# Correlation products and odd output products in other buffers, the correlation in swapped PSUM banks, and weight conversions moved within a group

**Profiler page.** How to read it: one execution, slowest core, us unless ns; L and a number is a source line. 1 busy time by engine, 2 the same in 40 slices (tenths; PEclk the granted TensorE clock), 3 DMA queues, 4 the chain that set the end, 5 groups by cost and what they waited for, 6 DMA issues and landing times. The chain is left out here.

```text
span 3573.3 us, 39189 instructions
## 1 busy us (share of the span) xinstructions
PE 3239.1 (91%) x15104; PEld 1781.9 (50%) x15104; DVE 1834.3 (51%) x2621; ACT 1130.7 (32%) x1784; POOL 1643.6 (46%) x760
## 2 busy tenths in 40 slices
PE   7599999999988888888887599999999999999999
PEld 4355555555545454545554244444444444444444
DVE  4277777777777676767676323232322323232321
ACT  1556556555555454544442101010100101010100
POOL 0677877877868585767672311122211122221111
PEclk9799999999999999899998799999999999999999
DMA  7124233333343434332412731111111111111110
GB/s 313 68 98 147 86 136 131 103 136 120 108 144 111 136 122 136 109 123 89 133 61 94 227 100 59 55 45 49 59 57 59 46 41 54 56 60 56 59 47 25
DMA packets 126457, 344.63 MB, mean 96 GB/s; under 512 B 7744, under 2 KB 24256, under 8 KB 108864
## 3 DMA queue, kind: packets, MB, share of 16 engines
q1 hardware_dynamic: 126272, 341.96, 27.8%
HBM read 253.59 MB, written 88.34 MB: 96 GB/s over the span
## 5 line engine op out<-in xcount | busy, mean ns | idle before, releaser
L1316 PE MATMUL ps<-w_hi,h_hi 128*128 128x512 f16 x2048 | 780.8, 381 | 18.2 <-issue 18.2
L1317 PE MATMUL ps<-w_lo,h_hi 128*128 128x512 f16 x2048 | 780.2, 381 | 0.0
L1318 PE MATMUL ps<-w_hi,h_lo 128*128 128x512 f16 x2048 | 779.6, 381 | 0.0
L1209 POOL TENSOR_TENSOR xt<-xt,vl 128x2048 f32<-128x2048 f32 x32 | 144.1, 4502 | 1017.5 <-DMA xt<-x_scratch 750.6
L898 PE MATMUL ps<-it,cp 128*128 128x256 f32 x1024 | 292.0, 455 | 193.4 <-DVE mhi L1006 185.5
L908 PE MATMUL ps<-op,it 128*128 128x512 f32 x1024 | 446.4, 594 | 16.5 <-DVE op L1016 16.5
L1423 DVE SCALAR_TENSOR_TENSOR xt<-ps,w_back,xt 128x512 f32<-128x512 f32 x128 | 96.0, 750 | 628.0 <-PE ps L1318 626.8
L898 PEld LDWEIGHTS ps<-it,cp 128*128 128x128 f32 x1024 | 236.3, 234 | 252.1 <-DVE mhi L1006 157.4
L840 PE MATMUL ps<-wt,fp 128*128 128x512 f16 x1536 | 339.7, 381 | 6.4 <-DVE wt L981 6.4
L1316 PEld LDWEIGHTS ps<-w_hi,h_hi 128*128 128x128 f16 x2048 | 201.1, 98 | 257.6 <-issue 30.5
L1318 PEld LDWEIGHTS ps<-w_hi,h_lo 128*128 128x128 f16 x2048 | 201.3, 98 | 244.4 <-issue 4.8
(11 more groups left out here) (163 smaller groups left out, 5668.4 us busy)
## 6 DMA issues: line engine op xcount, KB each, us to landing
cg<-ctx SPq DMA_DIRECT2D x32, 1024.0 KB, 5.2
xg<-x SPq DMA_DIRECT2D x32, 1024.0 KB, 7.7
xv<-x SPq DMA_DIRECT2D x32, 1024.0 KB, 5.6
x_scratch<-xv SPq DMA_DIRECT2D x32, 1024.0 KB, 4.4
xt<-x_scratch SPq DMA_DIRECT2D x32, 1024.0 KB, 4.9
out<-xt SPq DMA_DIRECT2D x32, 1024.0 KB, 3.9
xrow<-x SPq DMA_DIRECT2D x24, 1024.0 KB, 4.9
xrow<-w SPq DMA_DIRECT2D x16, 1024.0 KB, 4.9
```

The costliest lines, as they stand in the source:

```text
L1209: nc.gpsimd.tensor_tensor(xt[:, k, :], xt[:, k, :], vl[:, :], ALU.add).then_inc(vl_ok, 1)
L1316: nc.tensor.matmul(ps[:, c, :], h_hi[:, k, i, :], w_hi[:, i, cols], start=(i == 0), stop=False)
L1317: nc.tensor.matmul(ps[:, c, :], h_hi[:, k, i, :], w_lo[:, i, cols], start=False, stop=False)
L1318: last = nc.tensor.matmul(ps[:, c, :], h_lo[:, k, i, :], w_hi[:, i, cols], start=False, stop=(i == KT - 1))
```

**Old kernel.**

| | us |
|---|---|
| median of 3 runs (3580.63 to 3584.15) | 3581.42 |
| the profiled execution | 3575.05 |
| its span | 3573.3 |
| PE matmuls busy in the span | 3239.1 |
| DVE / ACT / POOL busy | 1834.3 / 1130.7 / 1643.6 |

**Task.**

```python
def _autocorrelation(Q, K, V):                    # 8 heads of 256 channels, L = 512
    qf, kf = fft(q, axis=L), fft(k, axis=L)
    corr = ifft(qf * conj(kf)).real
    w, idx = top_k(corr over L, 12)               # int(2 * log(512)) lags per channel
    w = softmax(w)
    out = sum_i w_i * v[min(idx_i + pos, L - 1)]
x = x + _autocorrelation(layernorm(x), ctx, ctx)
n = layernorm(x)
x = x + n @ kernel + bias + LoRA of the batch(n) + shared LoRA(n)
```

**Modification.**

1. **Buffers.** The correlation products go to `eo` and `cr` instead of `mr` and `mi`. The even output products stay in `mr`, `mi`, `mhr`, `mhi`. The odd ones go to `wd` and `mr`, the small ones of them to `cr`. `out_products` becomes `products_even` and `products_odd`, and the waits follow: the even products no longer wait for `corr_sums`.
2. **Banks.** Chunks 0 to 3 of the correlation go to banks 2, 3, 0, 1, and so do the four tiles of `c_spectrum` and `v_spectrum`. The correlation's first two chunks wait for `mr` and `mi` (`oprod` 2) and only the last two for `mhr` and `mhi` (`oprod` 4).
3. **ACT.** `store_spectrum` waits for the even products before `spe` and the odd ones before `spo`, no longer for all before both. `exponentials` stands ahead of `high_of_u`. The second `weights_high` stands after `corr_to_sbuf`, not at the end of the group.
4. **DVE and SP.** The second `weights_rest` stands in `top_lags` ahead of the reciprocal. On SP the second store and the next group's first load stand ahead of the group's x2 store.
5. **The scale.** DVE computes `weight_scales` inside group 16, after `corr_products`; ACT waits for it only at its first conversion. DVE's second loop runs over 2 batches instead of 3, with group 16 to 19 written out.

```diff
@@ SP step
+                        if convert:
+                            store_weights(b, g, 1)
+                            if lead:
+                                sp.wait_ge(s_wst, 32 * piece(b, g, 1) + 32)
+                                load_weights(*ahead(b, g, 1), 0)
                         sp.wait_ge(out_add, 4 * n + 4)
                         sp.dma_start(x2_g[b, :, :, g * GC:(g + 1) * GC], xv[:, :, :]).then_inc(s_st, 16)
...
-                        if convert:
-                            store_weights(b, g, 1)
-                            if lead:
-                                sp.wait_ge(s_wst, 32 * piece(b, g, 1) + 32)
-                                load_weights(*ahead(b, g, 1), 0)
@@ POOL corr_sums, out_sums
-                        nc.gpsimd.tensor_tensor(cp[:, 0::2, :], mr[:, 0::2, :], mr[:, 1::2, :], ALU.add).then_inc(cp_sum, 1)
-                        nc.gpsimd.tensor_tensor(cp[:, 1::2, :], mi[:, 1::2, :], mi[:, 0::2, :], ALU.subtract).then_inc(cp_sum, 1)
+                        nc.gpsimd.tensor_tensor(cp[:, 0::2, :], eo[:, 0::2, :], eo[:, 1::2, :], ALU.add).then_inc(cp_sum, 1)
+                        nc.gpsimd.tensor_tensor(cp[:, 1::2, :], cr[:, 1::2, :], cr[:, 0::2, :], ALU.subtract).then_inc(cp_sum, 1)
...
-                        for h in range(2):
+                        for h, (re, im) in enumerate(((mr, mi), (wd, mr))):
@@ ACT store_spectrum
+                        if later(b, g) and later(b, g - 1):
+                            act.wait_ge(oprod, 8 * m - 12)
                         act.wait_ge(spec, 4 * m + 1)
...
+                        if later(b, g) and later(b, g - 1):
+                            act.wait_ge(oprod, 8 * m - 8)
                         act.wait_ge(spec, 4 * m + 4)
@@ ACT step
                         if lead:
                             corr_to_sbuf(*ahead(b, g, 1))
+                        if convert:
+                            weights_high(b, g, 1)
                         if more:
-                            act.wait_ge(oprod, 8 * n + 8)
                             store_spectrum(*ahead(b, g, 2), 1)
                             store_spectrum(*ahead(b, g, 2), 0)
+                        if lead:
+                            exponentials(*ahead(b, g, 1))
                         if far:
                             high_of_u(*ahead(b, g, 3))
                         if lead:
-                            exponentials(*ahead(b, g, 1))
                             sums_of_top(*ahead(b, g, 1))
                             divide_w(*ahead(b, g, 1))
-                        if convert:
-                            weights_high(b, g, 1)
-                        else:
+                        if not convert:
                             sum_of_weights(b, g)
@@ PE correlation
-                        if later(b, g):
-                            pe.wait_ge(oprod, 8 * m - 4)
-                        else:
+                        if not later(b, g):
                             pe.wait_ge(v_out, 4)
                         for j in range(CT):
+                            if later(b, g):
+                                pe.wait_ge(oprod, 8 * m - (6 if j < 2 else 4))
...
-                                    last = nc.tensor.matmul(ps[:, j, h * HALF:(h + 1) * HALF], cp[:, s, j * P:(j + 1) * P],
+                                    last = nc.tensor.matmul(ps[:, TURN[j], h * HALF:(h + 1) * HALF], cp[:, s, j * P:(j + 1) * P],
@@ DVE
+                    def products_even(b, g):
+                        n, k = GPB * b + g, g % 2
+                        split = "p (a r) c -> p a r c"
+                        both = ps[:, 0:4, :].rearrange(split, a=2)
                         dve.wait_ge(c_out, 4 * n + 4)
+                        if later(b, g):
+                            dve.wait_ge(op_sum, 6 * n)
+                        dve.wait_ge(w_spec, 8 * n + 4)
+                        nc.vector.tensor_tensor(mr[:, :, :].rearrange(split, a=2), both, spe[:, k, :, 0:2, :], ALU.mult).then_inc(oprod, 1)
...
+                        dve.wait_ge(w_spec, 8 * n + 8)
+                        nc.vector.tensor_tensor(wd[:, :, :].rearrange(split, a=2), both, spo[:, k, :, :, :], ALU.mult).then_inc(oprod, 1)
+                        dve.wait_ge(cp_sum, 2 * n + (4 if lead else 2))
+                        nc.vector.tensor_tensor(cr[:, 0, :], ps[:, 5, :], spo[:, k, 1, 1, :], ALU.mult)
+                        nc.vector.tensor_tensor(cr[:, 1, :], ps[:, 5, :], spo[:, k, 1, 0, :], ALU.mult)
+                        dve.wait_ge(op_sum, 6 * n + 1)
+                        nc.vector.tensor_tensor(mr[:, :, :].rearrange(split, a=2), both, spo[:, k, :, ::-1, :], ALU.mult).then_inc(oprod, 1)
...
+                        if convert:
+                            weights_rest(*convert, 1)
                         dve.wait_ge(z_ok, 4 * m + 4)
```

More of the change, by code:

```diff
@@ new lines, in products_even @@
+                        if later(b, g):
+                            dve.wait_ge(op_sum, 6 * n)
+                        dve.wait_ge(w_spec, 8 * n + 4)
+                        nc.vector.tensor_tensor(mr[:, :, :].rearrange(split, a=2), both, spe[:, k, :, 0:2, :], ALU.mult).then_inc(oprod, 1)
+                        nc.vector.tensor_tensor(mi[:, :, :].rearrange(split, a=2), both, spe[:, k, :, 1:3, :], ALU.mult).then_inc(oprod, 1)
+                        nc.vector.tensor_tensor(mhr[:, :, :], ps[:, 0:2, :], spe[:, k, 1, 0:2, :], ALU.mult).then_inc(oprod, 1)
@@ L1072, in _ @@
                     corr_products(0, 0)
-                    top_lags(0, 0)
+                    top_lags(0, 0, None)
                     for g in range(GPB):
@@ L1078, in _ @@
                             step(b, g, True, False)
-                    weight_scales()
-                    with dve.Fori(B // 2, B - 1) as b:
+                    largest_weight()
+                    for g in range(GPB):
+                        step(B // 2, g, True, True, g == 0)
+                    with dve.Fori(B // 2 + 1, B - 1) as b:
                         for g in range(GPB):
```

97 lines of the change are left out of this document (44 added, 53 removed).

**Effect.** The edit saved 7.1% of the run time.

The changed kernel takes **3331.45 us** (median of 4 runs, 3328.88 to 3331.99), against 3582.78 us (3580.63 to 3597.29) for the kernel before beside it: ratio 0.929, 95% interval 0.926 to 0.931. Forecast were 3335 and a range of 3322 to 3400. The profiled execution has a span of 3327.1 us, against 3573.3: 246.2 us less, where the prediction's sum was 246. The sum is right as a whole, and that it is so to 0.4 us is luck: several gains came out larger than forecast, by some 11 us, and two losses larger by as much. Both sides are shown here.

The account below looks back on a forecast made before the run. PE was taken as the bound, losing time waiting at the correlation and in the lowered clock behind it. 85 + 162 - 8 + 7 = 246 us off 3575.05 gave 3329, median 3335 us; range 3322 to 3400.

Parts of the forecast that it names:

- the late piece: Second half: the load of kernel-matrix piece `wc` comes late, holding the products; interval 59.9 us against the first half's 54.5.
- The rival that the clock falls by itself: Correlation: its short matmuls lower the clock, not the gap; 48 us less gain, 3383; chance 0.12.
- the others: Rivals: second piece late, 3380, 0.12; DVE and ACT bound, 3437, 0.07; first half unchanged, 3420, 0.03; slower, 0.03.
- the signs of being wrong: PE waiting at the transposes or at `v_spectrum`, or the second half's interval differing from the first's.
- first half: Correlation interval falls from 54.5 to 49.1 us, by 3.8 of wait and 1.6 of clock: 81 us over 15.
- second half, steady: Correlation interval falls from 59.9 to 49.1 us once the conversions come in time: 162 us over 15.
- group 16: New scale and late first load leave `turn_row` 3.4 us late: 6 us given back, bounds 0 and 9 + 2.
- DVE's loop start: Start of DVE's second loop: one return stalls instead of two; 2 us given back, bounds 0 and 3 x 4.5.
- conversions in DVE's way: DVE's conversions, 1.28 us each, fit inside its cover or its wait for ACT; nothing taken off.
- last group: Final output, which waited 16.5 us for DVE: even products start some 6 us earlier; 7 us gained.
- lost clock: Correlation behind the 3.8 us gap: PEclk 0.80 instead of 1.00, costing 1.6 us a group.
- the slack of 3.3 us: Transposes: PE's output lasts 13.7 us while `wd` takes 10.4, so 3.3 us of delay there is hidden.

Follow-up runs that it names:

- the moves alone: The changed kernel with the old buffers and banks, keeping the new order of conversions, scale, exponentials and SP transfers: 3516.4 us, ratio 0.981 to the kernel before.
- the early load: The changed kernel with the load of the kernel matrix's first piece issued at the start of the block: 3335.0 us.

**Why the prediction was right, and where its terms were off.**

**The reason held.** PE was the bound and two things held it in the correlation block; the gap with the clock behind it (shown by the two kernels that bring it back), and the late piece (shown by the kernel with buffers and banks alone; which of the moves, ACT's order or SP's, brings it in time was not separated). The rival that the clock falls by itself, at 3383, is refuted. None of the others came: ACT's second conversion of a group starts without a wait (1093.68, behind the copies; 0.7 us at most but in the last group), its load having been issued 4.3 us after the start of the correlation (1090.23 and 1085.89), and PE has no wait at `v_spectrum`. The last two copies of the correlation are 1.73 us apart as forecast (538.71, 540.44); the first two stand behind other work of ACT and show nothing. But two of the signs of being wrong did come, both small: PE waited at the transposes (three times 0.8 us, and 6.64 in the last group, where 4.46 were before), and the interval of the second half is 49.2, not 48.8.

**Term by term**, the prediction's number first:

| term | forecast | measured |
|---|---|---|
| first wait | 3.8 | 196.08 - 191.52 = 4.6 |
| first half | 81 | 817.84 - 732.43 = 85.4 |
| second half, steady | 162 | 15 x (59.9 - 48.83) = 166 |
| group 16 | -6 | (61.15 - 48.83) + 2.1 = -14.4 |
| DVE's loop start | -2 | 0 |
| conversions in DVE's way | 0 | -3.1 |
| last group | 7 | 86.66 - 79.55 = 7.1 |
| sum | 246 | 245.6 |

- **The interval was 48.8, not 49.1.** The term "lost clock" was mis-sized: the correlation got 1.8 us shorter (8.86 - 7.07), where I took 1.6 from the pace of two copies. Of the 1.8 the clock is 1.7 (8.86 - 7.17, both behind a gap), which is the reading from PEclk; 0.1 goes with the gap itself.
- **Group 16** is the step that failed. The prediction asked when the load comes and took `turn_row` for 3.4 us late. Of POOL it said only that no wait of PE is released by it. That is true in the steady group; here POOL holds `turn_row`, which holds PE. The trace of before showed the idle time, and I did not look there; POOL's sums ended at 1066.81, only 0.7 us ahead of `turn_row` (1067.50), so there were two late chains and I followed one:

```profile
1049.03 0.38 POOL L625 PARTITION_ALL_REDUCE wtop<-wtop  x1 [6.07 <-DVE wtop L964]
1056.55 2.34 POOL L547 TENSOR_TENSOR qa<-xg 128x1024 f32<-128x1024 f32 x1 [7.14 <-issue]
```

  Before, POOL was through with its own work 5.3 us ahead of DVE's maximum (1042.96 against 1048.25), and started the reduction 0.8 us behind it. After, it is through only 1.4 us ahead (955.02 against 956.45) and starts 6.3 us behind (962.79). So what went on in POOL's 6 to 8 us was hidden by the wait for DVE, and the faster group took that cover away. The kernel that brings the long gap back (waiting for `wd`) shows the cover again: there POOL waits 6.03 us for DVE's maximum and reduces 1.0 us behind it. The 2.1 us in the table are the clock that is missing behind the gap, between the correlations of group 17 and 18 (1036.05 - 985.10 = 50.95, against 48.83).
- **The conversion ahead of the reciprocal** was costed at 1.28 us from the earlier trace rows, inside DVE's wait for ACT. It took 2.9 to 3.1 us in 11 of 16 groups, and PE waited for it in three. DVE in one of the three, its two sums `cr` at the head of `top_lags`, then the conversion; PE behind it; and DVE in a group in which PE did not wait:

```profile
1046.13 2.25 DVE L1035 TENSOR_TENSOR cr<-eo 128x1024 f32<-128x1024 f32 x1
1048.30 3.42 DVE L1036 TENSOR_TENSOR cr<-eo 128x1024 f32<-128x1024 f32 x1
...
1062.22 2.90 DVE L966 SCALAR_TENSOR_TENSOR wc<-wc,w_scale,wch 128x1024 f16<-128x1024 f32 x1
...
1068.55 1.96 PE L883 MATMUL ps<-ident,wd 128*128 128x128 f32 x16 [0.80 <-DVE wd L1061]
```

```profile
1194.52 1.23 DVE L1035 TENSOR_TENSOR cr<-eo 128x1024 f32<-128x1024 f32 x1
1195.66 2.31 DVE L1036 TENSOR_TENSOR cr<-eo 128x1024 f32<-128x1024 f32 x1
...
1208.46 3.07 DVE L966 SCALAR_TENSOR_TENSOR wc<-wc,w_scale,wch 128x1024 f16<-128x1024 f32 x1
```

  Only where the two sums are long as well (5.67 against 3.54 us) is the slack of 3.3 us, on which the prediction counted, used up. PE then waits 0.80 us and the interval is 49.84 (1085.89 - 1036.05): 3 x 1.0 = 3.1 us. The prediction named the transposes as the place where such an excess would show.
- **DVE's loop start**, 2 us, did not appear, on PE or on DVE: the waits of DVE in the block have none without a releaser. The kernel before had two, 4.44 (to 1293.14) and 4.53, with 2.06 us of PE's waiting behind each (at L840), and the buffers alone, with the same loop, 4.11 and 4.99. The changed kernel and the moves alone, whose second loop is one batch shorter, have none, where the prediction still expected one. So these 4 us of PE are part of the second half's gain. Why the last return costs nothing is open.
- **The last group** waits 9.87 us for its output, forecast about 9; its gain is counted from the start of correlation 31 to the first load of the next stage, 1673.92 to 1753.47. That the term fits to 0.1 is luck as well. The output's wait fell by 6.7 us as forecast, and 3.1 came from the correlation's own clock (10.19 to 7.07), which the term didn't have; against that stand a new wait of 2.96 us at the output before it and 2.2 more at the transposes, which it didn't have either.

**What to carry to other kernels.**

Read a wait back through every engine that feeds the one named, at each place that is unlike the steady group: a one-off reduction on an engine with slack cost more here than the transfer beside it. Two parts that shorten the same wait are priced together: alone these gave 118 and 65 us, done together 238 to 251. A gap on PE of 1.7 us cost 2.0 us a group, hardly more than its length; one of nearly 4 us cost 5.8, half as much again, in all but a few groups. So here a gap didn't have to be closed altogether to win the clock back; between these two lengths nothing was measured.

**What the runs showed of the hardware that was not expected.**

- **POOL around a reduction over partitions.** The instruction shows 0.38 us; with it go 7.76 us of idle time before and 11.29 behind in the changed kernel, 7.88 and 10.35 with the early load, 7.14 behind it in the kernel before, all without a releaser. None of the five kernels without the reduction has either. What fills them, and why the one behind got longer, is open.
- **A small DMA in the middle of this block** took 10.5 and 8.2 us as a store to DRAM (0.5 KB, 4 bytes from each partition), and 5.7 as a load, while the 512 KB load of a piece has a median of 3.4 us. Other traffic isn't the reason for the 8.2 (4% busy, as said). Whether the 4 bytes are was not tested.
- **DVE and POOL take turns.** The long operations of the group above fit with POOL's of the same time:

```profile
1046.01 1.29 POOL L577 TENSOR_TENSOR op<-wd 128x512 f32<-128x512 f32 x1
1047.26 3.39 POOL L580 TENSOR_TENSOR mr<-mr 128x1024 f32<-128x1024 f32 x1
...
1061.70 5.63 POOL L539 TENSOR_TENSOR cgl<-cg,uh 128x1024 fp32r<-128x1024 f32 x2
```

  The lengths of a free run are the shortest that the trace has: 1.22 us for L1035 and L1036, 1.27 for L966, 2.3 for a POOL operation of 128x1024. DVE's L1035 starts at 1046.13 and ends at 1048.38: read as standing until L577 ended (1047.30), it then ran 1.1 us. L580, begun at 1047.26, ends at 1050.65: standing until 1048.38, it ran 2.3. L1036, begun at 1048.30, ends at 1051.72: standing until 1050.65, it ran 1.1. L966 likewise, behind the first of the two L539 (1061.70, 2.33 long), and ran 1.1; the second L539, 3.33 long, stood for it in turn. The Trainium skill, "SBUF — State Buffer", section "🔬 SBUF: two separate sides", says that a DVE operation with two SBUF inputs and a POOL operation that reads SBUF share one port pair under an exclusive lock, and that the later one blocks. The trace agrees, to 0.2 us in these places; no run here changes POOL's work to test it. By this reading such a DVE operation costs its own length and up to one of POOL's operations, here up to 1.1 + 2.3 us; at 1.28 us the prediction had costed the conversion as if POOL stood still. Over the span DVE is busy 50 us and POOL 29 us longer than before, with the same number of instructions.
